# 32-row score matmuls, all 16 score units one image ahead, GpSimd maxima and deferred normalisation in a quantised vision block on eight cores

## The diff under test

S and ST use 32 partitions, those of one head, where they used 128: K is held once per image in the layout of Q and written there by GpSimd, and the DMAs that placed it are gone. One S unit is now one head with 256 queries (two matmuls of 256 columns, S_half). In even slots S_and_ST puts the two S halves between two pairs of ST matmuls; the three heads in such a slot lie on different partitions. In odd slots, and in all slots of the first images, a full-size matmul of 320 columns (busy), whose result is overwritten, goes ahead of the unit. Further full-size matmuls without use (keep_clock) stand where PE waits at the ends of stages. S is 16 units ahead in place of 21. The casts of the maxima move to GpSimd, in two halves per image, and Z and addq follow each half. For 26 of the 32 images, whose outputs this core does not keep, norm and minimum are replaced by a maximum and a minimum per query and head before division; GpSimd multiplies them by the reciprocals in three batches, and DVE reduces each batch once. Cut to its core:

```diff
+DIRECT = [*range(OWN), B - 2, B - 1]
+LATER = [n for n in range(B) if n not in DIRECT]
+BATCHES = [LATER[0:9], LATER[9:18], LATER[18:26]]
...
+def keep_clock(nc, count, bank, identb, ints):
+    for _ in range(count):
+        nc.tensor.matmul(bank, identb[:, :], ints, start=True, stop=True)
...
-        K = [keep(f"K{r}", [P, G, J, N], BF16) for r in range(3)]
+        k_place = [keep(f"K{r}", [P, J * G * N], BF16) for r in range(3)]
+        K = [k_place[r][:, 0:G * N].rearrange("p (g n) -> p g n", g=G) for r in range(3)]
+        rden_of, most_of, least_of = (k_place[r].bitcast(F32)[:, G * N // 2:G * N // 2 + 32 * len(LATER)] for r in range(3))
...
+        pe.wait_ge(s_vt, 2 * (NCH - 1))
+        keep_clock(nc, 40, pv[0][:, :, :], identb, pint[:, :, :])
...
-    def place(n):
-        r = n % 3
-        sp.wait_ge(s_ki, n)
-        if n >= 3:
-            sp.wait_ge(s_st, 8 * (n - 2))
-        for j in range(J):
-            for gm in range(2):
-                rows = slice(32 * j + D * gm, 32 * j + D * gm + D)
-                sp.dma_start(K[r][rows, gm::2, j, :], ki[r][rows, :, :]).then_inc(s_pl[r], 16)
...
     def k_ints(n):
-        if n > 3:
-            pool.wait_ge(s_pl[n % 3], placed(n - 3))
-        nc.gpsimd.tensor_scalar(ki[n % 3][:, :, :], raw[n % 2][:, 2:4, :], 1.0, -MAGIC, ALU.mult, ALU.add).then_inc(s_ki, 1)
+        if n >= 3:
+            pool.wait_ge(s_st, 8 * (n - 2))
+        for gm in range(2):
+            nc.gpsimd.tensor_scalar(K[n % 3][:, gm::2, :], raw[n % 2][:, 2:4, :], own1[:, gm:gm + 1], kone[:, gm:gm + 1],
+                                    ALU.mult, ALU.add).then_inc(s_ki, 1)
...
+    def part_of(k, m):
+        return parts_at[:, m::2, :, k:k + 32 * (J - 1) + 1:32]
+    def max_parts(n, m):
+        maxima = nm[n % 2][:, :, 8 * m:8 * m + 8].rearrange("p q (s j) -> p q s j", s=2)
+        pool.wait_ge(s_red, 16 * n + 8 * m + 8)
+        if n > 0:
+            pool.wait_ge(s_z, 2 * (n - 1) + m + 1)
+        nc.gpsimd.tensor_scalar(part_of(0, m), maxima, 1.0, 0.0, ALU.mult, ALU.add).then_inc(s_hi, 1)
+        pool.wait_ge(s_hi, 2 * n + m + 1)
+        nc.gpsimd.tensor_tensor(part_of(1, m), maxima, part_of(0, m), ALU.subtract).then_inc(s_m, 1)
+    def scale_batch(b):
+        first, last = LATER.index(BATCHES[b][0]), LATER.index(BATCHES[b][-1])
+        cols = slice(32 * first, 32 * last + 32)
+        pool.wait_ge(s_nc, 2 * BATCHES[b][-1] + 2)
+        pool.wait_ge(s_most, 2 * last + 2)
+        nc.gpsimd.tensor_tensor(most_of[:, cols], most_of[:, cols], rden_of[:, cols], ALU.mult).then_inc(s_batch, 1)
+        pool.wait_ge(s_norm, 2 * BATCHES[b][-1] + 2)
+        nc.gpsimd.tensor_tensor(least_of[:, cols], least_of[:, cols], rden_of[:, cols], ALU.mult).then_inc(s_batch, 1)
...
     for n in range(B):
+        max_parts(n, 1)
         if n + 2 < B:
-            ints(n + 2)
+            pool.wait_ge(s_rnd, 3 * n + 8)
+            k_ints(n + 2)
+            q_ints(n + 2)
+            v_ints(n + 2)
         if n + 3 < B:
-            rounds(n + 3, range(3))
+            rounds(n + 3, (0,))
+        if n + 1 < B:
+            max_parts(n + 1, 0)
+        if n + 3 < B:
+            rounds(n + 3, (1, 2))
+        for b in range(len(BATCHES)):
+            if n == BATCHES[b][-1] + 2:
+                scale_batch(b)
...
-        nc.tensor.matmul(pS[c % 2][:, :, :], Q[r][:, g, qt * P:qt * P + P], K[r][:, g, 2 * h2:2 * h2 + 2, :],
-                         start=True, stop=True).then_inc(s_S, 1)
-    def Z(n):
-        pe.wait_ge(s_m, n + 1)
-        if n >= 2:
-            pe.wait_ge(s_norm, 2 * n - 2)
-        for g in range(G):
+    def S_half(n, c, qt):
+        r, g, j = n % 3, c // J, head_of(c)
+        rows = slice(32 * j, 32 * j + 32)
+        return nc.tensor.matmul(pS[c % 2][:, qt, :], Q[r][rows, g, qt * P:qt * P + P], K[r][rows, g, :],
+                                start=True, stop=True)
+    def busy(c):
+        keep_clock(nc, 1, pS[c % 2][:, :, 0:160], identb, pint[:, :, 0:160])
+    def S(n, c):
+        S_room(n, c)
+        busy(c)
+        S_half(n, c, 0)
+        S_half(n, c, 1).then_inc(s_S, 1)
+    def Z(n, m):
+        pe.wait_ge(s_m, 2 * n + m + 1)
+        if 2 * n + m >= 3:
+            pe.wait_ge(s_norm, 2 * n + m - 2)
+        if 2 * n + m == 2:
+            pe.wait_ge(s_qT, 1)
+        for g in (2 * m, 2 * m + 1):
             for qt in range(2):
                 last = nc.tensor.transpose(zT[:, g, qt * P:qt * P + P], Tm[:, qt, g, :], identb[:, :])
         last.then_inc(s_z, 1)
-    def ST(n, g, h2):
-        r = n % 3
+    def ST_room(n, g, h2):
         if g % 2 == 0 and h2 == 0:
             pe.wait_ge(s_qT, 2 * n + g // 2 + 1)
         if 8 * n + 2 * g + h2 >= 2:
             pe.wait_ge(s_exp, 8 * n + 2 * g + h2 - 1)
+    def ST_part(n, g, h2, kt, j):
+        r, rows = n % 3, slice(32 * (2 * h2 + j), 32 * (2 * h2 + j) + 32)
+        return nc.tensor.matmul(pST[h2][:, j, kt, :], K[r][rows, g, kt * P:kt * P + P], qT[r][rows, g, :],
+                                start=True, stop=True)
+    def ST(n, g, h2):
+        ST_room(n, g, h2)
+        for kt in range(2):
+            for j in range(2):
+                last = ST_part(n, g, h2, kt, j)
+        last.then_inc(s_st, 1)
...
+    def S_and_ST(ahead, c, n, g, h2):
+        S_room(ahead, c)
+        if n < WARM:
+            busy(c)
+        S_half(ahead, c, 0)
+        ST_room(n, g, h2)
         for j in range(2):
-            for kt in range(2):
-                last = nc.tensor.matmul(pST[h2][:, j, kt, :], K[r][:, g, 2 * h2 + j, kt * P:kt * P + P], qT[r][:, g, :],
-                                        start=True, stop=True)
+            ST_part(n, g, h2, 0, j)
+        S_half(ahead, c, 1).then_inc(s_S, 1)
+        for j in range(2):
+            last = ST_part(n, g, h2, 1, j)
         last.then_inc(s_st, 1)
...
+    keep_clock(nc, 2, pST[0][:, 0, :, :], identb, pint[:, :, :])
     pe.wait_ge(s_rows, 2)
     nc.tensor.transpose(pM[:, 0:6], ext_rows, ident[0:6, 0:6]).then_inc(s_all, 1)
+    keep_clock(nc, 18, pST[0][:, 0, :, :], identb, pint[:, :, :])
     order = [0, 1, 2, 3, 4, 6, 5] + list(range(7, 16))
-    for c in range(16):
+    for c in range(LEAD):
         S(0, c)
-    Z(0)
-    for c in range(LEAD):
-        S(1, c)
+        keep_clock(nc, 1, pST[c % 2][:, 0, :, 0:160], identb, pint[:, :, 0:160])
+        if c == 11:
+            Z(0, 0)
     for n in range(B):
         for slot in range(16):
-            ahead, c = n + 1 + (slot + LEAD) // 16, (slot + LEAD) % 16
-            if ahead < B:
-                S(ahead, c)
+            ahead, c = n + (slot + LEAD) // 16, (slot + LEAD) % 16
             k = order[slot]
             if k % 2 == 0:
-                ST(n, k // 4, k // 2 % 2)
-            elif k > 3:
+                if ahead < B:
+                    S_and_ST(ahead, c, n, k // 4, k // 2 % 2)
+                else:
+                    ST(n, k // 4, k // 2 % 2)
+            elif ahead < B:
+                S(ahead, c)
+            if k % 2 == 1 and k > 3:
                 PV(n, k // 4 - 1, k // 2 % 2)
-            elif n > 0:
+            elif k % 2 == 1 and n > 0:
                 PV(n - 1, 3, k // 2)
-            if slot in (2, 6) and n > 0:
-                R(n - 1, slot // 6)
-            if slot == 13 and n + 1 < B:
-                Z(n + 1)
+            if slot == 4:
+                Z(n, 1)
+            if slot == 7 and n > 0:
+                R(n - 1, 1)
+            if slot == 12 and n + 1 < B:
+                Z(n + 1, 0)
+            if slot == 15:
+                R(n, 0)
     PV(B - 1, 3, 0)
     PV(B - 1, 3, 1)
-    R(B - 1, 0)
     R(B - 1, 1)
+    keep_clock(nc, 10, pST[0][:, 0, :, :], identb, pint[:, :, :])
...
     def reduce(n, c):
-        g, qt, h2 = c // 4, c // 2 % 2, c % 2
+        h = J * (c // J) + head_of(c)
         dve.wait_ge(s_S, 16 * n + c + 1)
-        nc.vector.tensor_reduce(nm[n % 2][:, qt, 4 * g + 2 * h2:4 * g + 2 * h2 + 2], pS[c % 2][:, :, :], AXX, ALU.max,
-                                negate=True).then_inc(s_red, 1)
-    parts_at = Tm[:, :, :, :].rearrange("p q g c -> p (q g c)").rearrange("p (a x) -> p a x", x=2 * P)[:, :, D:D + 2 * (P - D)]
-    parts_at = parts_at.rearrange("p a (s x) -> p a s x", s=2)
-    def part_of(k):
-        return parts_at[:, :, :, k:k + 32 * (J - 1) + 1:32]
-    def maxima_of(n):
-        return nm[n % 2][:, :, :].rearrange("p q (m s j) -> p (q m) s j", s=2, j=J)
-    def high(n):
-        dve.wait_ge(s_red, 16 * n + 16)
-        if n > 0:
-            dve.wait_ge(s_z, n)
-        nc.vector.tensor_copy(part_of(0), maxima_of(n)).then_inc(s_hi, 1)
-    def low(n):
-        dve.wait_ge(s_hi, n + 1)
-        nc.vector.tensor_tensor(part_of(1), maxima_of(n), part_of(0), ALU.subtract).then_inc(s_m, 1)
+        if n >= 2 and c % 8 == 0:
+            dve.wait_ge(s_m, 2 * (n - 2) + c // 8 + 1)
+        nc.vector.tensor_reduce(nm[n % 2][:, :, h], pS[c % 2][:, :, :], AXX, ALU.max, negate=True).then_inc(s_red, 1)
...
```

(154 more changed lines are left out.)

17 lines of the change are left out of this document (4 added, 13 removed).

## The computation

```python
B, N, C, H = 32, 256, 256, 16;  D = C // H            # D = 16
h = scharr_edges(x)                                   # (B, N, C)
qkv = fake_quant(h, -1) @ fake_quant(qkv_w, 0).T + qkv_b
q, k, v = qkv.reshape(B, N, 3, H, D).transpose(2, 0, 3, 1, 4)
# fake_quant without an axis: min and max over the whole tensor, 8 bits
attn = einsum('bhnd,bhmd->bhnm', fake_quant(q), fake_quant(k)) * D ** -0.5
attn = softmax(attn, -1)
out = einsum('bhnm,bhmd->bhnd', attn, fake_quant(v)).transpose(...).reshape(B, N, C)
h = layernorm(h + fake_quant(out) @ fake_quant(proj_w, 0).T + proj_b)
out = layernorm(h + experts(h))
```

## The kernel as it stood

| | |
|---|---|
| time, median of 3 runs | 967.13 us (966.26 to 968.7) |
| the profiled execution, its own time | 965.85 us |
| its span, slowest core (all cores) | 964.1 us (959.6 to 964.1) |
| granted clock, mean of the eight cores | 0.953 to 0.958 |
| busy: PE, PEld | 876.4 us (91%), 593.3 us (62%) |
| busy: DVE, ACT, POOL | 744.0 us (77%), 524.4 us (54%), 401.5 us (42%) |

### One profiled run, no edit

How to read it: one execution, slowest core, us unless ns; L and a number is a source line. 1 busy time by engine, 2 the same in 40 slices (tenths; PEclk the granted TensorE clock), 3 DMA queues, 4 the chain that set the end, 5 groups by cost and what they waited for, 6 DMA issues and landing times. The chain is left out here.

```text
span 964.1 us, 18010 instructions; the slowest of 8 cores (959.6 to 964.1 us)
## 1 busy us (share of the span) xinstructions
PE 876.4 (91%) x6709; PEld 593.3 (62%) x6788; DVE 744.0 (77%) x1582; ACT 524.4 (54%) x671; POOL 401.5 (42%) x465
## 2 busy tenths in 40 slices
PE   4999998999908999999999999999997499999996
PEld 4989997788702444444444444444443377788775
DVE  4888887699988999999999999999994464356323
ACT  3444544788602767787778777767776122222221
POOL 3247443487743323364456443333300623223322
PEclk9999999899956999999999999999999589999999
DMA  6645551396633233323321222122100100000000
GB/s 207 214 154 174 169 166 61 132 336 249 263 134 110 73 122 123 115 80 123 126 67 54 73 78 78 47 72 76 45 6 1 45 1 1 1 1 1 22 1 23
DMA packets 35335, 92.18 MB, mean 96 GB/s; under 512 B 6576, under 2 KB 16688, under 8 KB 35120
## 3 DMA queue, kind: packets, MB, share of 16 engines
q1 hardware_dynamic: 35248, 91.03, 27.7%
HBM read 59.68 MB, written 27.26 MB: 90 GB/s over the span
## 5 line engine op out<-in xcount | busy, mean ns | idle before, releaser
L1014 DVE TENSOR_REDUCE neg_max<-pS 128x2 f32<-128x512 f32 x512 | 342.1, 685 | 25.9 <-PE pS L860 18.5
L959 ACT ACTIVATE probs<-pST,exp_scale 128x1024 f32<-128x1024 f32 x256 | 281.3, 1114 | 128.5 <-PE pST L883 124.2
L860 PE MATMUL pS<-K,Q 128*128 128x512 bf16 x435 | 171.5, 395 | 9.8 <-DVE K L1007 7.4
L897 PE MATMUL pO<-probs,V 128*32 128x256 f32 x2048 | 163.4, 391 | 3.1 <-ACT ot L966 1.5
L883 PE MATMUL pST<-qT,K 128*128 128x256 bf16 x1024 | 154.2, 274 | 8.5 <-issue 4.6
L454 PE MATMUL pc<-band_hi,gray_hi 128*128 128x260 f32 x384 | 111.3, 290 | 16.6 <-POOL gray_lo L272 13.4
L883 PEld LDWEIGHTS pST<-qT,K 128*128 128x128 bf16 x1024 | 99.8, 98 | 39.3 <-issue 3.2
L860 PEld LDWEIGHTS pS<-K,Q 128*128 128x128 bf16 x512 | 49.6, 97 | 103.7 <-DVE neg_max L1014 63.0
L454 PE MATMUL pc<-band_hi,gray_lo 128*128 128x260 f32 x384 | 110.4, 288 | 0.0
L454 PE MATMUL pc<-band_lo,gray_hi 128*128 128x260 f32 x384 | 110.4, 287 | 0.0
L1249 POOL TENSOR_TENSOR prod_lo<-raw,prod_hi 128x512 fp32r<-128x512 f32 x36 | 47.3, 1313 | 129.5 <-ACT prod_hi L1320 129.5
(11 more groups left out here) (274 smaller groups left out, 1743.2 us busy)
## 6 DMA issues: line engine op xcount, KB each, us to landing
xin<-x SPq DMA_DIRECT2D x32, 768.0 KB, 4.5
raw<-qkv_scratch SPq DMA_DIRECT2D x32, 768.0 KB, 4.4
qkv_scratch<-qk SPq DMA_DIRECT2D x16, 1024.0 KB, 5.7
qkv_scratch<-vt SPq DMA_DIRECT2D x16, 512.0 KB, 2.9
K<-k_int SPq DMA_DIRECT2D x248, 16.0 KB, 1.8
gate_raw<-gate_t SPq DMA_DIRECT2D x4, 576.0 KB, 5.4
up_raw<-up_t SPq DMA_DIRECT2D x4, 576.0 KB, 5.4
down_raw<-down_t SPq DMA_DIRECT2D x4, 576.0 KB, 5.3
```

Of the source, the lines that this page charges most:

```text
L860: nc.tensor.matmul(pS[c % 2][:, :, :], Q[r][:, g, qt * P:qt * P + P], K[r][:, g, 2 * h2:2 * h2 + 2, :], start=True, stop=True).then_inc(s_ ...
L897: last = nc.tensor.matmul(pO[32 * j:32 * j + 32, g % 2, :], V[r][:, kt, 8 * (g // 2) + 2 * j + g % 2, :], pr_[g % 2][:, j, kt, :], start=( ...
L959: nc.scalar.activation(pr_[g % 2][:, 2 * h2:2 * h2 + 2, :, :], pST[h2][:, :, :, :], ACT.Exp, scale=esc[:, 0:1]).then_inc(s_exp, 1)
L1014: nc.vector.tensor_reduce(nm[n % 2][:, qt, 4 * g + 2 * h2:4 * g + 2 * h2 + 2], pS[c % 2][:, :, :], AXX, ALU.max, negate=True).then_inc(s_r ...
```

## Forecast, written ahead of the run

The prediction took PE and DVE to pace each other in the attention, with DVE setting the pace after the change. From 967 us it took 37 for shorter images and 5 for the clock: 925 us, range 896 to 957.

## Timing with the edit

New time over old: 1.0193, so slower.

The changed kernel takes 987.08 us (median of 4 runs, 983.77 to 1169.09) against 967.19 us; the ratio is 1.0193, with a 95% interval of 1.0156 to 1.0229. It is slower by 20 us where 42 us less were forecast. The ratio leaves out the run of 1169.09 us, in which seven cores ended between 960.0 and 983.7 us and core 4 at 1167.3 us, at a mean clock of 0.76. The profiled execution took 983.77 us. The first two views are its page (the busy shares in 40 slices, now of 24.5 us) and its list of cores.

What follows compares the result with a forecast made beforehand.

Steps and rivals of the forecast that it cites:

- the assumption that the idle matmuls of 320 columns would hold the clock: Attention: images were counted at full clock; a falling clock was named only as the strongest way to a slower result.
- PE loses about 3 us per image to heads on different rows: Even slots of the attention: score matmuls of different heads overlap, each slot shrinks by 0.3 to 0.4 us.
- The eight idle matmuls take back about 1 us: Odd slots of each image: eight idle matmuls return about 1 of the about 3 us that PE saves.
- DVE then sets the pace at 12.5 us: Attention images: DVE keeps 12.0 us of work plus half a microsecond of waits, 1.2 us less per image.
- the 37 us that were to be gained: Attention: the saving of 1.2 us per image, taken over 31 images.
- 32 of 128 rows count for less activity, so the clock may fall: Attention: half clock for a third of the images, 6 us more for each, gives about 985 us; slower 0.10.
- The idle matmuls at the ends of stages, where the clock stood at 0.50 with PE busy throughout, give 5 us: Ends of the attention stage: idle matmuls may keep the clock up there, worth about 5 us in all.

## Review

### Why the prediction was wrong

I forecast 925 us, by an image of 12.5 us and full clock throughout; measured were 987.08 us against 967.19 (ratio 1.0193, interval 1.0156 to 1.0229). The main cause of the slowdown is the granted clock in the first images of the attention: on five cores of the profiled execution it fell to 0.50 for 20 to 50 us while PE was busy. A core that held it ended at 964 to 965 us, the slowest at 981.9. With wider full-size idle matmuls in those images alone all cores held 1.00, and the kernel took 973.27 us. The step that failed for this is the assumption that the idle matmuls of 320 columns would hold the clock. The cause of the missing gain is another: what the matmuls of different heads side by side gave, the idle matmuls of the odd slots took back. An image is 16 slots: eight, called even here, with score matmuls of three heads (S and ST), and eight odd ones with an idle matmul, one head's S and mostly a product with V (PV).

- *PE loses about 3 us per image to heads on different rows.* The overlap is real and had the forecast size where nothing stood in its way: with the idle matmul of the steady images taken out, an even slot with no wait behind it took 0.23 us start to start, 0.43 less than the 0.66 of the kernel before (0.3 to 0.4 were forecast). In the changed kernel it took 0.33 or 0.43 us or longer, 0.41 on average, so that eight of them gave 2.1 us.
- *The eight idle matmuls take back about 1 us.* This is the step that failed for the steady images: the term was 2 to 3 times too small. Their 320 columns at 2.4 GHz are 0.13 us. They stand between matmuls on 32 rows and delay those behind them by 0.24 us, eight times 1.9 us, and they themselves start 0.09 us later behind 32-row matmuls than another 32-row matmul would (0.21 against 0.12), which is why the even slots gave less. A pair of slots takes 1.54 us before and 1.56 after, an image 13.7 and 14.0. With the idle matmul on 32 rows the delay was 0.14 us and an image took 13.6 us, so 0.10 us of it is the change between layouts. The Trainium skill says in TensorEngine Tiling (Array Packing), Key Properties, that changing the tiling mode drains TensorE; this trace agrees, at 0.10 us per change there.
- *DVE then sets the pace at 12.5 us.* Nearly right where it could be seen: with the idle matmul of the steady images taken out, an image took 12.8 us on a core at full clock, of which DVE was busy for 11.7 and idle for 1.1, where 12.0 and 0.5 were forecast. In the changed kernel DVE never got that far; it waited 12.1 us in 100 for PE, 4.4 before. The difference between 12.5 and 14.0 us is 1.5 us for each image. Over the 31 images of the forecast that is about 46 us: the 37 us that were to be gained, and 9 us lost.
- *32 of 128 rows count for less activity, so the clock may fall.* I named this as the strongest way to the other side, at 985 us, by half clock for a third of the images, and gave "slower" 0.10. The direction was right. That 985 us lies next to the measured 987.08 is luck: it was made of a gain in every image and half clock for ten of them, and measured were no gain and half clock for 20 to 50 us. The idle matmuls guard against the fall: in the profiled execution they failed in the first images only. They do not guard surely: in one of four executions one core ran at a mean clock of 0.76 and took 1167.3 us. That they are needed is shown by taking them away. Without those of the steady images the kernel took 1102.91 us, with the same ones on 32 rows 1189.05 us, and without those at the ends of stages 1248.35. Columns and order being equal between 128 and 32 rows of that one matmul, it is the rows that matter, or the two changes of layout per idle matmul that go with them; no run separates these.
- *The idle matmuls at the ends of stages, where the clock stood at 0.50 with PE busy throughout, give 5 us.* Not shown. The reading was right behind the attention only, where PE was busy for all of 770 to 775 us; ahead of it, from 285 to 305 us, PE was busy for 2.3 to 4.4 of each 5 us and waited in between. On core 2, the slowest in both profiles, the part behind the attention went from 217.9 to 213.9 us, but on core 0 from 215.3 to 215.9. Put into the kernel before by themselves, together with those of the first image, they raised the mean clock by 0.02 and changed the time by a ratio of 1.0022. Where PE waits for DVE, a faster PE is worth nothing. In the changed kernel they have another use: they bring the attention to its start at full clock, which without them its matmuls regained between 350 and 370 us on four cores, after 600 us on one and on three cores of eight not at all.

The sum on the slowest core, from the profiles before and after: the first S matmul starts at 287.1 and 284.5 us, 2.6 less; from there to the start of the last attention minimum 459.1 and 483.5 us, 24.4 more; from there to the end 4.0 less; together 17.8 of the spans' 964.1 and 981.9. On core 0, which held the clock, the attention grew by 3.6 us only (460.1 to 463.7). So about 20 of the 24.4 us are the clock, and the rest is 0.3 to 0.4 us for each image, less what the first image won at full clock.

What stays open is why the clock fell on core 2 at 287 us, on four others between 297 and 300 us and on three not at all, with the same instructions at nearly the same times, and why it stayed down on core 4 of the execution of 1169.09 us, by an estimate from its mean clock of 0.76 and the levels 0.50 and 1.00 for some 500 us. The runs show that with wider full-size matmuls it did not come in four executions, not what decides between cores.

### What to carry to other kernels

Matmuls on fewer rows do the same work side by side, but the granted clock has to be read on every core before the gain is counted: busy PE at 0.50 is the sign, and the slowest core of eight decides. A full-size matmul put among small ones is priced by the start-to-start distances that it stretches, change of layout included, and not by its columns. When two engines pace each other, take one kernel without the added work and read a stretch at full clock, even if the whole run is ruined by the clock: that stretch tells what the idea would be worth at full clock, here 0.9 us of 13.7 for an image.

### What the runs showed of the hardware

- A core can stay at half clock for hundreds of microseconds with PE busy 100% of the time. With the idle matmul of the steady images on 32 rows, 722 matmuls passed from 500 to 600 us at 0.50 on core 4 against 1,123 at 1.00 on core 0, in one execution of one program. The Trainium skill, in TensorE: Matmul & The Clock Gate, What's actually happening, lets sustained busyness release the gate. Core 4 was busy throughout and not released, so for score and idle matmuls on 32 rows the measurement decides against it. Where they are on 128 rows the trace agrees: in the kernel before with the idle matmuls added, the clock was back 3 to 7 us after each fall at the start of the attention.
- Putting the idle matmul of every second slot on 32 rows in place of 128 let the clock fall for the rest of the attention on four cores of eight in the profiled execution (1137.1 to 1194.3 us), and left the other four 14 us faster (949.3 to 951.0 us).
- Three matmuls of 256 columns on different rows start within 10 ns of one another and take 0.28 us each; two of them on the same rows follow at 0.12 us, near their 256 columns at 2.4 GHz (0.107 us).
- A change between a 128-row and a 32-row matmul cost about 0.10 us either way (0.24 against 0.14 us from the idle matmul to the next, 0.21 against 0.12 us from the 32-row matmuls to the idle one).
